# Gate logits and one up product moved in TensorE's order, at the seam between layer 0's attention and its MLP

### Which function is being tuned?

```python
x = x + tanh(g_xattn[0]) * attention0(layernorm(x), ctx)     # 32 heads of 128, output product with Wo
h = layernorm(x)
logits = h @ gate_w                                          # 512 -> 8
routing, _ = top_k(logits, 2)
shared = (relu(h @ up_w) ** 2) @ down_w                      # 512 -> 1024 -> 512
expert = (h @ fc1_w) @ expert_w                              # 512 -> 256 -> 256, the latent expert
routed = (expert * sum(routing, -1, keepdims=True)) @ fc2_w  # 256 -> 512
x = x + tanh(g_ffn[0]) * (layernorm(shared + routed) * gamma + beta)
...                                                          # layer 1
```

### What does the change do?

The gate logits of the first half go into the last attention step, in front of the last output product; those of the second half go in front of the first down product, into bank 2 instead of bank 3. Layer norm's last transpose of attention (`ln_transpose(2 * B - 1)`) goes behind the latent product. One up product of each half goes between the latent expert and the latent output. ScalarE splits the fc1 weights ahead of a layer-norm copy, and takes the logits before that copy and before the next weights; GpSimd splits the fc1 weights ahead of the last layer-norm power.

```diff
+        def gate_bank(half):
+            return bank[3 - half]
...
             steps_of(pool, step)
+            for c in range(C_FC, C_FC + 2):
+                late_low(c)
             ln_power(2 * B - 1)
-            for c in range(C_FC, C_DOWN):
+            for c in range(C_FC + 2, C_DOWN):
                 late_low(c)
...
             steps_of(act, step)
-            ln_high(2 * B - 2)
             act.wait_ge(o_mm, STEPS)
             late_high(C_FC)
             late_high(C_FC + 1)
-            act.wait_ge(y_mm, STEPS)
-            late_high(C_FC + 2)
-            late_high(C_FC + 3)
             for half in range(2):
                 if half:
                     act.wait_ge(ln_stat, 2 * B + 3)
                 act.wait_ge(m_gateT, half + 1)
-                act.copy(logitT, bank[3][0:NE, :]).then_inc(m_gate_row, 1)
+                act.copy(logitT, gate_bank(half)[0:NE, :]).then_inc(m_gate_row, 1)
                 if not half:
+                    ln_high(2 * B - 2)
+                    act.wait_ge(y_mm, STEPS)
+                    late_high(C_FC + 2)
+                    late_high(C_FC + 3)
                     ln_high(2 * B - 1)
                     late_high(C_FC + 4)
...
+                if n is not None and n == STEPS + 1:
+                    pe.wait_ge(pt_lo, 2 * STEPS)
+                    pe.wait_ge(ln_lo, B + HALF)
+                    gate_logits(0)
                 if n is None or n >= 2:
                     pe.wait_ge(o_lo, 16 * i + c - 1)
...
             pe.wait_ge(s_exp, 2 * STEPS)
-            pe.wait_ge(pt_lo, 2 * STEPS)
-            pe.wait_ge(o_lo, STEPS)
-            pe.wait_ge(y_acc, STEPS)
-            pe.wait_ge(ln_lo, B + HALF)
-            gate_logits(0)
+            latent(0)
             ln_transpose(2 * B - 1)
-            latent(0)
             gate_rows(0)
             up(0, 0, 2)
             latent_expert(0)
+            up(0, 2, 3)
+            pe.wait_ge(o_lo, STEPS)
+            pe.wait_ge(y_acc, STEPS)
             latent_out(0)
-            up(0, 2, IT)
+            up(0, 3, IT)
+            pe.wait_ge(ln_lo, 2 * B)
+            pe.wait_ge(m_relu, IT - 1)
+            gate_logits(1)
             for b in range(HALF):
                 down(b)
             pe.wait_ge(m_relu, IT)
-            pe.wait_ge(ln_lo, 2 * B)
-            gate_logits(1)
             latent(1)
...
             latent_expert(1)
             ln_transpose(2 * B + 2)
+            up(1, 2, 3)
             latent_out(1)
             ln_transpose(2 * B + 3)
-            up(1, 2, IT)
+            up(1, 3, IT)
```

More of the change, by code:

```diff
@@ L1650, in _, with gate_logits @@
                     job(len(JOBS) - 2 + h // 2)
+            def gate_logits(half):
+                pe.wait_ge(gatew_lo, 1)
+                pe.wait_ge(identr_made, 1)
+                contract(pe, gate_bank(half), [(gate_wide(k), tokens(HT, k, half * 512, 512)) for k in range(KT)]).then_inc(m_gateT, 1)
             def step(i, c):
@@ L1711, in _ @@
             steps_of(pe, step)
[L1714 to L1718, removed]
             def gate_rows(half):
```

### What does the profiler show before the change?

The page is one execution under the profiler, slowest core; times in us unless marked ns, Lnnn a source line. Parts: engine busy times, 40 slices in busy tenths (PEclk is TensorE's granted clock), DMA queues, the critical chain, the costliest instruction groups (busy, mean ns, idle before and its releaser), DMA issues.

```text
span 1079.3 us, 15785 instructions
## 1 busy us (share of the span) xinstructions
PE 1030.8 (96%) x5869; PEld 859.6 (80%) x5869; DVE 612.2 (57%) x1058; ACT 511.2 (47%) x1179; POOL 417.2 (39%) x334
## 2 busy tenths in 40 slices
PE   7999989999999999999999999989999979888898
PEld 5788878888888888888888888867778857665786
DVE  6722345555555555555555556854755679997643
ACT  4322255555555555555555554733023367776242
POOL 1500333333333333333333332643603467766254
PEclk9999999999999999999999999999999999999799
DMA  8836622222222222222222222421001211211320
GB/s 288 246 110 193 192 85 82 87 88 88 88 89 88 88 88 89 89 88 88 83 81 81 82 87 88 127 70 58 20 1 48 71 40 50 60 40 51 119 97 21
DMA packets 80698, 97.87 MB, mean 91 GB/s; under 512 B 8670, under 2 KB 43230, under 8 KB 80624
## 3 DMA queue, kind: packets, MB, share of 16 engines
q1 hardware_dynamic: 78224, 92.66, 27.6%
q0 software_dynamic: 2400, 4.21, 1.2%
HBM read 77.70 MB, written 22.81 MB: 93 GB/s over the span
## 4 chain that ended last, share of the span: by engine, by line
PE 81%; DVE 11%; issue 3%; ACT 2%; DMA 2%; POOL 1%; SPq 1%; POOLq 0%; DVEq 0%; ACTq 0%
PE PS L440 23%; PE PS L441 22%; PE PS L442 22%; PE PS L1685 5%; PE PS L2012 4%; DVE work L1443 3%; DVE max L1450 1%; PE PS L1952 1%; DVE stats L1161 1%; DMA Kscr<-arena 1%; DVE oneh L1408 1%; PE PS L1580 1%; PE PS L1989 1%; DVE arena L1266 1%; DVE arena L1287 1%
## 5 line engine op out<-in xcount | busy, mean ns | idle before, releaser
L440 PE MATMUL PS<-arena 128*128 128x512 f32 (+1 forms) x1016 | 375.1, 369 | 15.3 <-DVE arena L1155 7.4
L442 PE MATMUL PS<-arena 128*128 128x512 f32 (+1 forms) x1016 | 371.0, 365 | 0.0
L441 PE MATMUL PS<-arena 128*128 128x512 f32 (+1 forms) x1000 | 364.8, 365 | 0.0
L732 POOL TENSOR_TENSOR work<-work,rinv 128x1024 f32<-128x1024 f32 x64 | 121.3, 1895 | 338.4 <-DVE rinv L1257 338.4
L440 PEld LDWEIGHTS PS<-arena 128*128 128x128 f32 x1016 | 193.2, 190 | 50.2 <-issue 9.1
L442 PEld LDWEIGHTS PS<-arena 128*128 128x128 f32 x1016 | 192.9, 190 | 31.1
L441 PEld LDWEIGHTS PS<-arena 128*128 128x128 f32 x1000 | 190.4, 190 | 28.3
L942 ACT ACTIVATE work<-PS,nmax 128x256 f32<-128x256 f32 x256 | 119.2, 471 | 68.2 <-DVE nmax L1241 68.2
L1241 DVE TENSOR_REDUCE nmax<-PS 128x2 f32<-128x512 f32 x128 | 87.7, 686 | 78.2 <-PE PS L442 78.2
L935 ACT CAST arena_end<-PS 128x512 fp32r<-128x512 f32 x64 | 37.5, 586 | 178.9 <-PE PS L442 178.9
L440 PE MATMUL PS<-arena,arena_end 128*128 128x512 f32 x264 | 108.8, 412 | 2.2 <-DVE arena_end L1250 1.5
(11 more groups left out here) (177 smaller groups left out, 1343.2 us busy)
## 6 DMA issues: line engine op xcount, KB each, us to landing
arena<-Kscr SPq DMA_DIRECT2D x64, 256.0 KB, 3.0
arena<-Vscr SPq DMA_DIRECT2D x64, 256.0 KB, 2.6
raw<-in_Wq SPq DMA_DIRECT2D x32, 256.0 KB, 3.6
Kscr<-arena SPq DMA_DIRECT2D x32, 256.0 KB, 2.8
Vscr<-arena SPq DMA_DIRECT2D x32, 256.0 KB, 2.9
raw<-in_Wo SPq DMA_DIRECT2D x32, 256.0 KB, 3.6
raw<-in_expertT SPq DMA_DIRECT2D x32, 256.0 KB, 2.8
XR<-XW SPq DMA_DIRECT2D x8, 257.0 KB, 4.0
```

What stands on the lines that cost most here:

```text
L440: pe.matmul(acc, w[0], m[0], start=first, stop=False)
L441: pe.matmul(acc, w[0], m[1], start=False, stop=False)
L442: return pe.matmul(acc, w[1], m[0], start=False, stop=last)
L732: pool.tensor_tensor(pr, pr, rinv[:, c % 2, :].unsqueeze(2).broadcast_to([P, QUAD, KEYS]), ALU.mult).then_inc(p_norm, 1)
```

### How long did it take before?

| | before |
|---|---|
| Median of 3 runs | 1082.67 us (1082.33 to 1083.39) |
| The profiled execution's own time | 1081.01 us |
| Its span in the profile | 1079.3 us |
| TensorE (PE) busy | 1030.8 us, 96% |
| VectorE (DVE) busy | 612.2 us, 57% |
| ScalarE (ACT) busy | 511.2 us, 47% |
| GpSimd (POOL) busy | 417.2 us, 39% |
| Chain that ended last | PE 81%, DVE 11%, issue 3%, ACT 2%, DMA 2% |

### Did it help?

Faster: a run takes 0.68% less time than it did.

| | before | after |
|---|---|---|
| Median of 6 runs | 1082.19 us (1080.70 to 1083.39) | 1075.01 us (1073.35 to 1076.23) |
| Ratio to before | | 0.9932, 95% interval 0.9921 to 0.9944 |
| The profiled execution's own time | 1081.01 us | 1073.35 us |
| Its span in the profile | 1079.3 us | 1071.6 us |
| TensorE (PE) busy | 1030.8 us | 1026.7 us, 96% |

The change makes the kernel 7.2 us faster; by the interval of the ratio, 6.1 to 8.5 us.

What follows compares the result with a forecast made beforehand. The prediction took TensorE, busy for 96% of the span, to bound the kernel; its terms, 3.0 + 2.9 + 0.75 - 1.1 = 5.5 us saved, gave 1077.2 us, with a range of 1074.6 to 1080.4 us.

Steps and rivals of the forecast that it cites:

- About 3 us at the end of attention, less 1.1 us for a new wait on the routing sum: End of attention: nearly all TensorE standstill goes, about 3 us; the second up product then starts about 1.1 us late.
- About 2.9 us behind the latent expert: Before the latent outputs: an up product covers TensorE's 1.5 and 1.0 us stands; with shorter waits inside, about 2.9 us.
- 0.75 us in front of the downs: First down product: the second half's gate logits cover TensorE's 0.75 us wait for the last activation rows.
- Later stages hang on TensorE and should shift with it: Behind the changed stretch: later stages depend on TensorE and should move earlier with it; no separate size given.
- The late copy holds ScalarE, and a later stage hands back the rest: Layer-norm copy on ScalarE: routing, relu, activation rows slip 3 us each; about 1085 us; slower by over 0.2%: chance 0.05.
- The sum of 5.5 us: Total saving forecast: 3.0 at the end of attention, 2.9 behind the latent expert, 0.75 before the downs, less 1.1.

### Why was the prediction right, and where its sum was short?

The main cause of the 7.2 us is that TensorE no longer stands still between the last attention step and the end of layer 0's MLP. Between two fixed points on TensorE, the transposes in the last attention step and those in front of the first layer-1 query, that stretch became 6.76 us shorter, from 134.67 to 127.91 us. Three parts, each run alone, shortened it: the end of attention by 2.07 us, the up products behind the latent expert by 3.60, the second half's gate logits in front of the downs by 1.09, together 6.76.

**"About 3 us at the end of attention, less 1.1 us for a new wait on the routing sum."** Both sizes came out. The transposes of the gate logits came 3.17 us earlier, and with this part alone 1.06 us of it was lost up to the latent output, where ScalarE handles the late layer-norm copy and a weight before the latent rounding. Net 2.07 us by the trace, 2.8 us (1.3 to 4.3) by the times. The step to 3 us was in part luck: the prediction found 2.7 us of standing still, said that nearly all of it goes, and wrote 3.0 without a reason for the difference.

The prediction named the gate logits, the moved transposes and the earlier weights together, and the runs show that the weights must go with the new order. With the weights alone split earlier the stretch was 0.73 us shorter. With the whole change in place but the weights split late, it was 0.99 us longer than before, and the kernel took 1082.03 us, as long as before, although the other two parts, worth 4.69 us, were in it: the gate logits that had kept TensorE busy during the split are gone from there, and it stood 4.90 us in one piece. In the profiled execution the granted clock then fell to 0.50 for the first half of a product, and that product took another 2.61 us. The Trainium skill's page "TensorE: Matmul & The Clock Gate", section "What's actually happening", states two levels of the clock, 1.2 and 2.4 GHz; the trace agrees, with 0.43 us from matmul to matmul against 0.23. The gate logits and the moved transposes were not run apart from each other.

**"About 2.9 us behind the latent expert."** The direction and mechanism were right, the size was short: with only the up products moved the stretch lost 3.60 us and the kernel took 1078.24 us. This is the term that was mis-sized most. I took the idle times that the profile prints, 1.49 and 1.01 us, and allowed 0.4 us for shorter waits. The matmuls ahead of the first latent output (at 734.90) and ahead of the first half's waiting down product (at 762.86) are, before,

```profile
733.01 0.39 PE L442 MATMUL PS<-arena 128*128 128x512 f32 x1
...
761.71 0.40 PE L442 MATMUL PS<-arena 128*128 128x512 f32 x1
```

From start to start, the first latent output came 1.89 us behind the matmul ahead of it, where 0.23 is the pace: 1.66 us lost, not 1.49; and shorter waits inside the latent output added more than I allowed for. What the trace shows of the difference is that matmuls printed as 0.39 us long start every 0.23, so an idle time counted from a printed end leaves out some 0.16 us at each hole. The Trainium skill's "Perfetto Trace Analysis", section "Tensor Engine Instruction (MATMUL, LD_WEIGHTS)", says that a matmul's end is estimated by the profiler and not measured; no run here can show that.

**"0.75 us in front of the downs."** Short, in part for the same reason: from start to start the wait was 1.15 us, 0.92 over the pace, and with only the second half's gate logits moved the stretch lost 1.09 us. The last 0.17 us were not followed up.

**"Later stages hang on TensorE and should shift with it."** Shown for a delay: with 24 more matmuls in the changed kernel's MLP, its stretch grew by 5.44 us and the time by about 5.4 us (give or take 1.7). For the gain, the 6.76 us in the stretch and the 7.2 us in the time agree.

**"The late copy holds ScalarE, and a later stage hands back the rest."** This way to a slower kernel did not come about. The copy cost 1.06 us up to the latent output, and behind the 0.75 us wait for the routing sum no new wait on TensorE appeared up to 815 us.

The sum of 5.5 us was thus 1.3 us short of the 6.76 us in the stretch: 0.7 of it behind the latent expert, 0.3 in front of the downs, 0.2 at the end of attention, and the rest rounding. The terms missed in the same direction; none made up for another. The measured 7.2 us (6.1 to 8.5) agrees with 6.76. The 0.87 us that the profiled pair differs by behind the MLP is not shown to come from the change. Between 868 and 900 us the granted clock was 0.86 after and 0.95 before, but all the kernels with only a part of the change show 0.84 there, so the profile before is the odd one. Between 990 and 1023 us it was 0.90 after and 0.74 before, and the kernels scatter from 0.69 to 0.90. What sets where it dips was not tried.

### What carries over to other kernels?

A hole on the bounding engine is filled by independent work from later, but look at what that work used to cover: here the gate logits had hidden a weight split, and with the split left in its old place the kernel lost again all that the rest of the change gained. Size a hole by the distance between the starts of the matmuls around it, less the pace, and not by the printed idle time. When a change has several parts, compare a stretch between two fixed points on the bounding engine; single parts of 1 us are seen there, and are near the limit of the times.

### What did the runs show of the hardware?

In the kernel with the new order but the fc1 weights split late, one wait of 4.90 us on TensorE was followed by a granted clock of 0.50 for twelve 128x512 matmuls (0.43 us apart instead of 0.23). In the kernel before, waits of 0.96, 0.67 and 0.43 us, with products between them, left it at 1.00 from 704 to 758 us (the third number from the end):

```profile
704.00:758.00 54.00, 49.69 (x220) 39.27 (x219) 27.66 (x47) 21.24 (x40) 19.74 (x18) 1.00 0.24 69
```

So in that one trace the long wait and the slow product behind it cost 7.75 us together, not 4.9. That the wait brought the clock down is argued from this order of events; no other run has such a wait.
